# Alternating average buffers, double partial maxima and a later gate product in a binary convolution with channel attention and a state-space scan

## The chip, the cores and the metric

The kernel runs on one core of a Trainium2 chip. The metric is the device time of one execution in microseconds (us): the median of the runs, which is to be compared with the changed kernel. An image of the work takes about 100 us, and sixteen images pass one after another through the stage that the change touches.

## The reference

The input x has the shape 16 x 112 x 112 x 256 (image, row, column, channel). Two layers are added to it in turn, each computed from a group normalisation of x:

```
x = x + depthwise_3x3(sign(gn(x)), sign(kernel))          # layer 0
v = gn(x)                                                 # layer 1
gate = sigmoid(fc(mean_hw(v)) + fc(max_hw(v)))            # one value for a channel
xc   = v * gate
m    = mean_c(xc); feat = [m, max_c(xc)]                  # two maps of an image
ma   = xc * sigmoid(scan(m)); sa = xc * sigmoid(conv7x7(feat))
x = x + relu(batchnorm(ma + sa))
```

fc is a product with w1, a relu, and a product with w2. The state-space scan and the 7 x 7 convolution need the maps of whole images; the batch normalisation needs all images.

## The kernel before

An image is held with 128 channels on the partitions, in two channel halves j, and its pixels are cut into seven units of two parts. A step h of the image stage (0 to 13) is one unit in one channel half. The four engines TensorE (PE), VectorE (DVE), ScalarE (ACT) and SyncE (SP, which only issues transfers) each have a list written out by hand, `image(i)`, that runs over h. Nothing but semaphores and the order of these lists sets the order of the work.

Three pieces of work are interleaved in step h of image i:

- The convolution of image i: PE makes 18 products (taps) from `signs` (line 1440) into one of the two `turn` banks; ACT packs the result (`pack`, line 843); DVE adds it to x (`add_convolution`, line 1122) and keeps the maximum; ACT squares the sum (`square`, line 851); SP stores it (line 676).
- The loading of image i + 1: SP loads tiles of x, PE turns tiles 2h - 2 and 2h - 1 (`turn_tile`, line 1338) into the PSUM tile `tile_ps`, and ACT moves each to SBUF (`evacuate`, line 835). A tile may be moved only when the store of the same place of an earlier image has landed. PE turns the next tile only when the last is moved.
- The channel attention of image i - 1, which works on strips c behind by a fixed number of steps (a step below 0 belongs to the image before):

```
def strip_at(i, h, lag):
    s = (i - 1) * NP + h - lag
    return divmod(s, NP) if s >= 0 else None
```

With lag 3 ACT applies the gate (`apply_gate`, lines 882 and 886; for strips 2 to 9 DVE takes one half, `gate_half`, line 1199). With lag 4 DVE takes the larger of the two channel halves (`max_halves`, line 1209). With lag 5 PE sums channels (`channel_sums`, line 1373) into a `turn` bank, turns the maxima (`blocks_back`, line 1387) and ACT copies the sums out (`average`, line 900) into one of two buffers `srow`, while DVE reduces the turned maxima into `pmax` (`reduce_blocks`, line 1220). SP writes each pair of averages to HBM (`sums_out`). When all 14 strips of an image are reduced, PE turns `pmax` (`max_rows`, line 1400) and ACT copies it out (line 893).

PE starts step h + 1 only when ACT has copied the averages of the strip before out of the `turn` bank that it will write, and when DVE has made the signs of the step after next.

Between two images stands the small chain that makes the next image's mean and this image's statistics. DVE sums x, PE adds over groups (line 1344), DVE makes the mean (lines 1048 and 1049) and the first signs (line 1071). The variance, the reciprocal deviation and the inputs of the gate follow between the signs. In step 1 PE then makes `hidden` (line 1356, the product with w1), ACT its relu (line 865), PE `gate` (line 1362, the product with w2), DVE `gate_argument` (line 1178), ACT `gate_exp` (line 869) and DVE `image_gate` (line 1185 on). All these small products lie in columns 960 and above of `tile_ps`, in the same PSUM bank as the end of a turned tile.

After the sixteen images come the scan, the 7 x 7 convolution and two passes over all images, which the change leaves as they are.

Of the kernel before, what the change touches and what calls it, by code (L numbers as in the profile page):

```python
# [5 lines left out]
def binary_conv_then_gated_ssm_block(  # L6
# [77 lines left out]
    with ctx:  # L84
# [72 lines left out]
        bnsum = sb("bnsum", [P, NB, 2 * NJ])  # L157
        pmax = sb("pmax", [P, 2 * NS * TG])
        pmax_rows = sb("pmax_rows", [2 * NS * TG, P])
# [161 lines left out]

        rows_ps = max_ps[1][0:2 * NS * TG, 384:384 + P]

# [324 lines left out]
        with nc.Block() as block:  # L648
            @block.sync
            def _(sp):  # L650
# [27 lines left out]
                def sums_out(i, s):  # L678
                    sp.wait_ge(averaged, i * NP + 2 * s + 2)
                    sp.dma_start(feat_d[0, i, s * SP:(s + 1) * SP].rearrange("(a q n) -> q a n", a=2, q=4),  # L680
                                 srow[s % 2][0:P:32, :, :]).then_inc(sum_out[s % 2], 16)

# [17 lines left out]
                def first_group(h):  # L700

                    if h == 0:
                        sp.wait_ge(turned, NB * NTILE)
                        sp.wait_ge(feats_out, 16 * GI + 1)
                        for b in range(2):
                            sp.wait_ge(sum_out[b], 16 * GI * turns(b, 2, NS) + 1)
# [60 lines left out]
                for b in range(2):  # L767
                    sp.wait_ge(sum_out[b], NB * 16 * turns(b, 2, NS) + 1)

# [50 lines left out]
            def _(act):  # L820
# [69 lines left out]
                def max_rows(i):  # L890
                    act.wait_ge(rows_turned, i + 1)
                    act.wait_ge(feats_out, i * 16 + 1)
                    nc.scalar.activation(pmax_rows[:, :], rows_ps, ACT.Identity).then_inc(rows_made, 1)

                def average(i, c):
                    s, b = c // 2, c // 2 % 2
                    act.wait_ge(summed, i * NP + c + 1)
                    if c % 2 == 0:
                        act.wait_ge(sum_out[b], i * (16 * turns(b, 2, NS)) + 16 * (s // 2) + 1)
                    nc.scalar.activation(srow[b][:, c % 2, :], sum_ps(c), ACT.Identity).then_inc(averaged, 1)  # L900
# [5 lines left out]
                def image(i):  # L906
                    first, more, channels = i == 0, i + 1 < NB, i >= 1
                    for h in range(NP):
                        u, j = divmod(h, NJ)
                        last = h == NP - 1  # L910
                        if 2 <= h < NP - 1 and more:
                            evacuate(i + 1, 2 * h - 2)
                        if last and more:
                            evacuate(i + 1, NTILE - 3)
                        if h == 5 and i >= 2:
                            max_rows(i - 2)
                        pack(i, h, first)
                        if last and more:
                            evacuate(i + 1, NTILE - 2)
                            evacuate(i + 1, NTILE - 1)  # L920
                        if h == 1 and channels:
                            hidden(i - 1)
                        if (at := strip_at(i, h, 5)) and h >= 1:
                            average(*at)
                        if h >= 2 and not last and more:
                            evacuate(i + 1, 2 * h - 1)
                        if h == 0 and more:
                            evacuate(i + 1, 1)
                        if h >= 1:
                            square(i, (h - 1) // NJ, (h - 1) % NJ, first)  # L930
                        if h == NP - 2 and more:
                            evacuate(i + 1, NTILE - 4)
                        if last:
                            if i + 2 < NB:
                                evacuate(i + 2, 0)
                            square(i, NU - 1, 1, first)
                            if more and channels:
                                average(i - 1, 9)
                        if at := strip_at(i, h, 3):
                            apply_gate(*at)  # L940
                        if h == 1 and channels:
                            gate_exp(i - 1)
# [40 lines left out]
            def _(dve):  # L983
# [228 lines left out]
                def reduce_blocks(i, c):  # L1212

                    if c == 0:
                        if i >= 1:
                            dve.wait_ge(rows_turned, i)
                    for q in range(2):
                        t0, t1 = 4 * q, min(4 * q + 4, TG)
                        dve.wait_ge(max_turned, i * NRED_STEPS + 2 * c + q + 1)
                        nc.vector.tensor_reduce(pmax[:, c * TG + t0:c * TG + t1],  # L1220
                                                max_ps[q][:, 0:(t1 - t0) * P].rearrange("p (t c) -> p t c", c=P),
# [8 lines left out]
                def image(i):  # L1230
                    more, channels = i + 1 < NB, i >= 1
                    for h in range(NP):
                        u, j = divmod(h, NJ)
                        if h == 1 and channels:
                            gate_argument(i - 1)
                        if h >= 2 and u + 2 < NU:
                            make_signs(i, u + 2, j)
                        if at := strip_at(i, h, 4):
                            max_halves(*at)
                        if at := strip_at(i, h, 5):  # L1240
                            reduce_blocks(*at)
# [71 lines left out]
            def _(pe):  # L1313
                pe.wait_ge(consts_made, 2)

                def turn_tile(i, n):
# [13 lines left out]
                    else:  # L1330
                        pe.wait_ge(evacuated, i * NTILE + (n if n < NTILE - 1 else NTILE - 2))
                        if n == 1 and i >= 2:
                            pe.wait_ge(shift_made, i - 1)
                        if n == 2 and i >= 2:
                            pe.wait_ge(gexp_in, i - 1)
                    ring = turned_ps(n) if i else first_ring[n % 3]
                    for t in range(TG):
# [40 lines left out]
                def blocks_back(i, c):  # L1378

                    pe.wait_ge(maxed, i * NP + c + 1)  # L1380
                    for q in range(2):
                        if c == 0 and i >= 1 and q == 1:
                            pe.wait_ge(rows_made, i)
                        if c >= 1:
                            pe.wait_ge(reduced, i * NRED_STEPS + 2 * c + q - 1)
# [12 lines left out]
                def max_rows(i):  # L1398
                    pe.wait_ge(reduced, i * NRED_STEPS + NRED_STEPS)
                    nc.tensor.transpose(rows_ps, pmax[:, :], ident[:, :]).then_inc(rows_turned, 1)  # L1400

# [22 lines left out]
                def image(i):  # L1424
# [5 lines left out]
                    for h in range(NP):  # L1430
# [12 lines left out]
                        if u == 0:  # L1443
                            for t in range(9):
                                tap(0, t)
                                if t < 3:
                                    nc.tensor.matmul(turn[h % 2][:, 0:W], taps[:, j, t, :], above[:, t:t + W],
                                                     start=False, stop=False)
                                if t == 5 and more and (h == 1 or first):
                                    turn_tile(i + 1, h)  # L1450
# [5 lines left out]
                        else:  # L1456
                            for t in range(9):
                                if t == 5 and h == 5 and i >= 2 and more:
                                    max_rows(i - 2)
                                if t == 5 and not more:  # L1460
                                    spatial(h)
                                if t == (3 if h == last else 5) and more:
                                    turn_tile(i + 1, 2 * h - 2)
# [5 lines left out]
                        if h == 1 and channels:  # L1469
                            if more:  # L1470
                                pe.wait_ge(evacuated, (i + 1) * NTILE + 2)
                            hidden(i - 1)
# [8 lines left out]
                        if at:  # L1481
# [3 lines left out]
                            else:  # L1485
# [3 lines left out]
                                blocks_back(*at)  # L1489
                        if h == 1 and channels:  # L1490
                            gate(i - 1)
                        if 2 <= h < last and more:
# [80 lines left out]
        g2_p = scratch[:, :].bitcast(fp32)[:, G0 + NB * NS * NJ:G0 + 2 * NB * NS * NJ].rearrange("p (n j o) -> p n j o", n=2 * NS, j=NJ)  # L1573
        wsum = sb("wsum", [P, NB, 2 * NJ])
        bn = sb("bn", [P, 12, NJ])
# [453 lines left out]
```

## Time and profile before

| | |
|---|---|
| median of 3 runs | 3327.27 us (3323.25 to 3329.84) |
| profiled execution, span | 3373.7 us (no other time of it is given) |
| PE busy | 2587.4 us (77%) |
| DVE busy | 2976.3 us (88%) |
| ACT busy | 2701.0 us (80%) |
| DMA, mean over the span | 364 GB/s |

A row of the timeline gives the start, the duration, the engine, the line, the operation with its output and inputs, and in brackets how long the engine sat idle before it and what ended that. Matmul ends are modelled, so a PE row can overlap the next. L1440 is line 1440 of the kernel before. A clock of 1.00 is the full 2.4 GHz of TensorE.

### The profile page before, as it was taken

Reading aid. Unit: us, or ns where it says so; the run is one execution under the profiler, and the core shown is the slowest. Engines: PE = TensorE matmul, PEld = TensorE weight load, DVE = VectorE, ACT = ScalarE, POOL = GpSimd, SP = SyncE. Lnnn points to the kernel's source line nnn. Section 1 sums busy time; section 2 is a strip of 40 time slices with the busy share of each in tenths; the row PEclk is TensorE's granted clock in tenths of the full one; section 3 lists DMA queues with packets and bytes.
Section 4 is the critical chain, followed back from the end, with each engine's and each line's share of the span. In section 5 each row is a group of like instructions: output and inputs, shape, how many; then the busy total and the mean of one; then the engine's idle time right before and its main releaser. Section 6 shows DMA issues by size and latency. Waiting matters only on the chain. (4 is left out here: it accounts for less than half of the span.)

```text
span 3373.7 us, 50742 instructions
## 1 busy us (share of the span) xinstructions
PE 2587.4 (77%) x17105; PEld 1657.5 (49%) x17105; DVE 2976.3 (88%) x4060; ACT 2701.0 (80%) x3772; POOL 56.8 (2%) x111
## 2 busy tenths in 40 slices
PE   7899999999999999999976333333776776766676
PEld 5566666666566666665432000000555555555555
DVE  8788999889998889988886999998999899888787
ACT  6788888888888888887763888887888888877777
POOL 3000000000000000000001100000000000000000
PEclk9999999999999999999986555555877778777767
DMA  8899999999999999998755999996999999999997
GB/s 318 328 374 399 386 367 366 364 368 401 374 364 365 369 398 384 366 367 335 274 129 122 380 420 419 420 421 261 382 428 430 428 426 420 415 386 374 373 369 289
DMA packets 199056, 1227.97 MB, mean 364 GB/s; under 512 B 29792, under 2 KB 38936, under 8 KB 157644
## 3 DMA queue, kind: packets, MB, share of 16 engines
q1 hardware_dynamic: 195884, 1223.41, 91.1%
q0 software_dynamic: 2976, 2.00, 0.3%
q8 instruction: 117, 1.92, 0.2%
q14 instruction: 79, 0.65, 0.0%
HBM read 805.14 MB, written 420.17 MB: 363 GB/s over the span
## 5 line engine op out<-in xcount | busy, mean ns | idle before, releaser
L1440 PE MATMUL psum<-signs,taps 128*128 128x448 f16 x4032 | 855.4, 355 | 29.4 <-DVE signs L1071 14.4
L1554 PE MATMUL psum<-signs,picked 12*128 12x448 bf16 x896 | 334.4, 517 | 340.4 <-DMA signs<-gate_scratch 276.6
L1945 ACT ACTIVATE stage<-psum 128x512 f32<-128x512 f32 x784 | 407.5, 614 | 209.1 <-DMA out_dram<-stage 186.7
L1440 PEld LDWEIGHTS psum<-signs,taps 128*128 128x128 f16 x4032 | 386.8, 98 | 351.7 <-issue 33.8
L1965 DVE SCALAR_TENSOR_TENSOR xc<-xt,curs,psum 128x1792 f32<-128x1792 f32 x222 | 452.0, 2077 | 121.7 <-PE psum L1554 119.2
L835 ACT ACTIVATE xt<-psum 128x896 f32<-128x896 f32 x416 | 378.0, 910 | 151.8 <-PE psum L1338 128.0
L1757 DVE SCALAR_TENSOR_TENSOR xc<-xt,curs,psum 128x1792 f32<-128x1792 f32 x224 | 455.8, 2077 | 34.0 <-PE psum L1554 33.1
L1691 ACT ACTIVATE xc<-xc 128x1792 f32<-128x1792 f32 x224 | 380.0, 1697 | 95.9 <-DVE xc L1757 95.9
L1122 DVE CUSTOM_DVE_ANT_0 xt<-scratch,xt 128x896 f32<-128x896 int8 x416 | 435.7, 1084 | 14.2 <-ACT scratch L843 14.2
L1338 PE MATMUL psum<-ident,stage 128*128 128x128 f32 x3066 | 410.2, 276 | 16.4 <-DMA stage<-x_dram 10.6
L1933 ACT ACTIVATE xc<-xc,bn,curs 128x1792 f32<-128x1792 f32 x224 | 411.1, 1899 | 7.6 <-DVE xc L1965 4.2
L1910 PE MATMUL psum<-ident,last_unit 128*128 128x128 f32 x1568 | 288.0, 355 | 157.2 <-ACT stage L1945 129.3
L1910 PE MATMUL psum<-ident,signs 128*128 128x128 f32 x1568 | 285.8, 353 | 141.1 <-ACT stage L1945 123.4
L851 ACT ACTIVATE hsum<-xt,mean 128x1792 bf16<-128x1792 f32 x208 | 370.2, 1780 | 23.8 <-DVE x1max_p L1122 23.8
L1338 PEld LDWEIGHTS psum<-ident,stage 128*128 128x128 f32 x3066 | 354.5, 143 | 63.6 <-issue 24.2
L1554 PEld LDWEIGHTS psum<-signs,picked 12*128 12x128 bf16 x896 | 87.5, 118 | 548.8 <-DVE xc L1757 379.8
L1910 PEld LDWEIGHTS psum<-ident,last_unit 128*128 128x128 f32 x1568 | 255.3, 213 | 202.0 <-ACT stage L1945 167.1
L1910 PEld LDWEIGHTS psum<-ident,signs 128*128 128x128 f32 x1568 | 254.6, 212 | 186.8 <-ACT stage L1945 155.7
L1209 DVE TENSOR_TENSOR stage<-xc 128x896 f32<-128x896 f32 x224 | 243.8, 1088 | 67.5 <-ACT xc L882 54.1
L1220 DVE TENSOR_REDUCE pmax<-psum 128x4 f32<-128x512 f32 x448 | 257.7, 617 | 50.9 <-PE psum L1387 45.3
L1071 DVE SCALAR_TENSOR_TENSOR signs<-xt,mean,signs 128x896 f16<-128x896 f32 x208 | 240.3, 1155 | 7.4
L843 ACT ACTIVATE scratch<-psum,border 128x896 int32<-128x896 f32 x224 | 223.8, 999 | 21.1 <-PE psum L1440 21.0
(222 smaller groups left out, 2830.4 us busy)
## 6 DMA issues: line engine op xcount, KB each, us to landing
xt<-x_scratch SPq DMA_DIRECT2D x210, 1792.0 KB
out_dram<-stage SPq DMA_DIRECT2D x112, 1792.0 KB, 13.6
stage<-x_dram SPq DMA_DIRECT2D x219, 896.0 KB, 9.0
xc<-x_scratch SPq DMA_DIRECT2D x210, 896.0 KB, 8.2
x_scratch<-xt SPq DMA_DIRECT2D x208, 896.0 KB, 8.5
x_scratch<-last_unit SPq DMA_DIRECT2D x16, 896.0 KB, 8.9
signs<-ssm_scratch SPq DMA_DIRECT2D x14, 448.0 KB, 4.6
xc<-ssm_scratch SPq DMA_DIRECT2D x14, 448.0 KB, 5.0
```

What stands on the lines that cost most here:

```text
L835: nc.scalar.activation(dst, src, ACT.Identity, scale=XL if part else 1.0, accum_out=xsum_p[:, j, 2 * u + part:2 * u + part + 1]).then_inc( ...
L851: nc.scalar.activation(squares.rearrange("p (a n) -> p a n", a=2), unit(i, j, u), ACT.Square, scale=-1.0, bias=mean0[:, i % 2, j:j + 1], a ...
L1122: nc.vector.tensor_tensor_reduce(out=px, in0=conv, in1=px, scale=1.0 / XL if part else 1.0, scalar=-3.0e38, op0=ALU.add, op1=ALU.max, accu ...
L1338: ins = nc.tensor.transpose(ring[:, t * P:(t + 1) * P], xin[b][:, t, j * P:(j + 1) * P], ident[:, :])
L1440: return nc.tensor.matmul(turn[h % 2][:, b * 512:b * 512 + HB], taps[:, j, t, :], signs[:, j, r:r + RT // 2, dw:dw + W], start=t == 0, sto ...
L1554: last = nc.tensor.matmul(dst[:, b, :], picked[:, b * P:(b + 1) * P], gate_rows[:, s * BW:(s + 1) * BW], start=True, stop=True)
L1691: nc.scalar.activation(u, u, ACT.Square, accum_out=g2_p[:, n, j, bass.ds(it, 1)]).then_inc(squared3, 1)
L1757: nc.vector.scalar_tensor_tensor(quarters(xc[n % 2][:, j, :]), slot_quarters(s, j), curs[:, h, j:j + 1], gate_quarters(gate_ps3[n % 2]), A ...
L1910: last = nc.tensor.transpose(out_ps[k % 4][:, v * C + j * P:v * C + (j + 1) * P], block_in, ident[:, :])
L1933: nc.scalar.activation(u, u, ACT.Relu, bias=bn[:, 7, j:j + 1], scale=curs[:, h, NJ + j:NJ + j + 1]).then_inc(relu_made, 1)
L1945: nc.scalar.activation(outs[n % 2][:, 2 * k:2 * k + 2, :].rearrange("p t c -> p (t c)"), out_ps[k % 4], ACT.Identity).then_inc(staged, 1)
L1965: nc.vector.scalar_tensor_tensor(quarters(xc[n % 2][:, j, :]), slot_quarters(s, j), curs[:, h, j:j + 1], gate_quarters(gate_ps4), ALU.add, ...
```

## The change

Four things are done.

- The buffers of the averages alternate over all strip pairs of all images, not anew within each image. An image has seven pairs, so before, the last pair of one image and the first of the next used the same buffer.
- `pmax` is kept twice, by the parity of the image. `max_rows` moves from step 5 to step 6 (up to image 14; the last image keeps step 5), its output for the first images moves from the bank of `blocks_back` to columns 896 to 1023 of `tile_ps`, and tile 11 of the next image now waits until ACT has copied it out.
- In the loading, tile 1 of the next image is turned at the end of step 1 and no longer inside it; ACT moves it in step 1, behind the averages. `hidden` no longer waits for the move of tile 1. `gate` moves from the end of step 1 into step 2, ahead of tap pair 3, and waits for the move of tile 1; tile 2 moves from ahead of tap pair 5 to ahead of tap pair 7 in step 2. On DVE, `gate_argument` stands behind `max_halves` of step 1, where it stood ahead of it.
- `gate_exp` is written at the start of step 2 where it stood at the end of step 1, which is the same place in ACT's order. `wsum` of a later stage takes the memory of `weighted`.

```diff
-        pmax = sb("pmax", [P, 2 * NS * TG])
+        pmax = sb("pmax", [P, 2, 2 * NS * TG])
...
+        def rows_ps(i):
+            if i < NB - 3:
+                return tile_ps[0:2 * NS * TG, TP:TP + P]
+            return max_ps[1][0:2 * NS * TG, 384:384 + P]
...
                 def average(i, c):
-                    s, b = c // 2, c // 2 % 2
+                    g = i * NS + c // 2
+                    b = g % 2
                     act.wait_ge(summed, i * NP + c + 1)
                     if c % 2 == 0:
-                        act.wait_ge(sum_out[b], i * (16 * turns(b, 2, NS)) + 16 * (s // 2) + 1)
+                        act.wait_ge(sum_out[b], 16 * (g // 2) + 1)
...   ACT, image(i)
+                        if h == 2 and channels:
+                            gate_exp(i - 1)
...
-                        if h == 5 and i >= 2:
+                        if i >= 2 and h == (6 if more else 5):
                             max_rows(i - 2)
...
-                        if h == 0 and more:
+                        if h == (1 if channels else 0) and more:
                             evacuate(i + 1, 1)
...   DVE
-                    if c == 0:
-                        if i >= 1:
-                            dve.wait_ge(rows_turned, i)
+                    if c == 0 and i >= 2:
+                        dve.wait_ge(rows_turned, i - 1)
...
-                        if h == 1 and channels:
-                            gate_argument(i - 1)
                         if h >= 2 and u + 2 < NU:
                             make_signs(i, u + 2, j)
                         if at := strip_at(i, h, 4):
                             max_halves(*at)
+                        if h == 1 and channels:
+                            gate_argument(i - 1)
...   PE, turn_tile(i, n)
                         if n == 1 and i >= 2:
                             pe.wait_ge(shift_made, i - 1)
+                            pe.wait_ge(hid_in, i - 1)
                         if n == 2 and i >= 2:
                             pe.wait_ge(gexp_in, i - 1)
+                        if n == 11 and i >= 3:
+                            pe.wait_ge(rows_made, i - 2)
...   PE, blocks_back(i, c)
-                        if c == 0 and i >= 1 and q == 1:
+                        if c == 0 and i >= NB - 2 and q == 1:
                             pe.wait_ge(rows_made, i)
-                        if c >= 1:
+                        if i >= 1 or c >= 1:
                             pe.wait_ge(reduced, i * NRED_STEPS + 2 * c + q - 1)
...   PE, image(i)
-                                if t == 5 and more and (h == 1 or first):
+                                if t == 5 and more and first:
                                     turn_tile(i + 1, h)
...
-                                if t == 5 and h == 5 and i >= 2 and more:
+                                if t == 5 and h == 6 and i >= 2 and more:
+                                    pe.wait_ge(evacuated, (i + 1) * NTILE + 2 * h - 2)
                                     max_rows(i - 2)
...
+                                if t == 3 and h == 2 and channels:
+                                    if more:
+                                        pe.wait_ge(evacuated, (i + 1) * NTILE + 2)
+                                    gate(i - 1)
-                                if t == (3 if h == last else 5) and more:
+                                if t == (3 if h == last else 7 if h == 2 else 5) and more:
                                     turn_tile(i + 1, 2 * h - 2)
...
                         if h == 1 and channels:
                             if more:
-                                pe.wait_ge(evacuated, (i + 1) * NTILE + 2)
+                                pe.wait_ge(evacuated, (i + 1) * NTILE + 1)
                             hidden(i - 1)
...
-                        if h == 1 and channels:
-                            gate(i - 1)
+                        if h == 1 and channels and more:
+                            turn_tile(i + 1, 1)
```

## Rows read from the trace of the kernel before

**Rows 1.** The page's first line.

```profile
span 3373.7 us, 50742 instructions
```

**Rows 2.** Busy time by stretch: PE, PEld, DVE, ACT, POOL, clock, DMA share, GB/s.

```profile
200.00:1600.00 1400.00, 1324.97 (x10648) 851.39 (x10646) 1270.28 (x2455) 1203.66 (x1874) 2.50 (x2) 1.00 0.94 372
```

**Rows 3.** Waits, 200 to 1600 us: engine, line, releaser, us in total, times, longest.

```profile
ACT hsum L851 <- DVE x1max_p L1122: 18.4, 14, 4.3
...
PE psum L1362 <- ACT hid L865: 13.1, 12, 1.1
...
PE psum L1440 <- ACT hsum L900: 12.2, 29, 1.9
ACT hsum L900 <- DMA feat_scratch<-hsum: 11.7, 12, 2.4
PE psum L1440 <- DVE signs L1071: 11.2, 16, 1.5
...
PE psum L1356 <- ACT xt L835: 8.0, 7, 2.3
PE psum L1356 <- ACT last_unit L835: 7.2, 6, 2.1
PE psum L1400 <- DVE pmax L1220: 7.0, 13, 1.0
```

**Rows 4.** Timeline, DVE: the mean of images 2, 8, 9 and 15.

```profile
221.16 0.16 DVE L1048 TENSOR_SCALAR mean_low<-psum 128x2 f32<-128x2 f32 x1 [0.48 <-PE psum L1344]
...
840.97 0.16 DVE L1048 TENSOR_SCALAR mean_low<-psum 128x2 f32<-128x2 f32 x1 [0.48 <-PE psum L1344]
...
945.46 0.16 DVE L1048 TENSOR_SCALAR mean_low<-psum 128x2 f32<-128x2 f32 x1 [0.48 <-PE psum L1344]
...
1565.11 0.16 DVE L1048 TENSOR_SCALAR mean_low<-psum 128x2 f32<-128x2 f32 x1 [0.48 <-PE psum L1344]
```

**Rows 5.** Timeline, PE, image 8: gate, steps 3 and 5, max_rows, step 6.

```profile
856.55 0.60 PE L1362 MATMUL psum<-hid,w 16*128 16x1 f32 x4 [1.09 <-ACT hid L865]
...
864.30 2.08 PE L1440 MATMUL psum<-signs,taps 128*128 128x448 f16 x10 [0.24 <-ACT hsum L900]
...
878.36 2.08 PE L1440 MATMUL psum<-signs,taps 128*128 128x448 f16 x10 [0.25 <-ACT hsum L900]
881.48 0.32 PE L1400 MATMUL psum<-ident,pmax 128*98 128x128 f32 x1 [1.04 <-DVE pmax L1220]
...
888.05 2.07 PE L1440 MATMUL psum<-signs,taps 128*128 128x448 f16 x10 [1.40 <-ACT hsum L900]
```

**Rows 6.** Timeline, DVE, image 8: signs of step 2, addition of step 0, maximum.

```profile
854.88 1.16 DVE L1071 SCALAR_TENSOR_TENSOR signs<-xt,mean,signs 128x896 f16<-128x896 f32 x1
...
856.97 1.08 DVE L1122 CUSTOM_DVE_ANT_0 xt<-scratch,xt 128x896 f32<-128x896 int8 x1
...
858.71 1.09 DVE L1209 TENSOR_TENSOR stage<-xc 128x896 f32<-128x896 f32 x1 [0.57 <-DVE st L1178]
```

**Rows 7.** Timeline, ACT, image 8, steps 0 to 5.

```profile
852.41 0.92 ACT L835 ACTIVATE xt<-psum 128x896 f32<-128x896 f32 x1 [2.13 <-DMA x_scratch<-xt]
...
858.10 1.79 ACT L851 ACTIVATE hsum<-xt,mean 128x1792 bf16<-128x1792 f32 x1 [1.36 <-DVE x1max_p L1122]
...
863.81 0.34 ACT L900 ACTIVATE hsum<-psum 128x224 f32<-128x224 f32 x1
...
883.85 0.26 ACT L893 ACTIVATE pmax_rows<-psum 98x128 f32<-98x128 f32 x1
884.12 1.01 ACT L843 ACTIVATE scratch<-psum,border 128x896 int32<-128x896 f32 x1
887.55 0.36 ACT L900 ACTIVATE hsum<-psum 128x224 f32<-128x224 f32 x1 [2.42 <-DMA feat_scratch<-hsum]
```

**Rows 8.** SP's issue of step 3's store in image 8 (timeline).

```profile
877.58 0.54 SPq L676 DMA_DIRECT2D x_scratch<-xt  x1
```

**Rows 9.** DMA issues, step 3's store in image 13: KB, us to landing.

```profile
x_scratch<-xt SPq DMA_DIRECT2D x1, 896.0 KB, 9.1
```

More of the change, by code:

```diff
@@ L320, in pair @@
             return (k - 2) % NP
-        rows_ps = max_ps[1][0:2 * NS * TG, 384:384 + P]
+        def rows_ps(i):
+            if i < NB - 3:
+                return tile_ps[0:2 * NS * TG, TP:TP + P]
+            return max_ps[1][0:2 * NS * TG, 384:384 + P]
         def turned_ps(n):
@@ L680, in sums_out @@
                     sp.dma_start(feat_d[0, i, s * SP:(s + 1) * SP].rearrange("(a q n) -> q a n", a=2, q=4),
-                                 srow[s % 2][0:P:32, :, :]).then_inc(sum_out[s % 2], 16)
+                                 srow[(i * NS + s) % 2][0:P:32, :, :]).then_inc(sum_out[(i * NS + s) % 2], 16)
                 def max_out(i):
@@ L705, in first_group @@
                         for b in range(2):
-                            sp.wait_ge(sum_out[b], 16 * GI * turns(b, 2, NS) + 1)
+                            sp.wait_ge(sum_out[b], 16 * turns(b, 2, GI * NS) + 1)
                         sp.dma_start(bands_flat, bands_d).then_inc(bands_in, 16)
@@ L767, in _ @@
                 for b in range(2):
-                    sp.wait_ge(sum_out[b], NB * 16 * turns(b, 2, NS) + 1)
+                    sp.wait_ge(sum_out[b], 16 * turns(b, 2, NB * NS) + 1)
             @block.gpsimd
@@ L892, in max_rows @@
                     act.wait_ge(feats_out, i * 16 + 1)
-                    nc.scalar.activation(pmax_rows[:, :], rows_ps, ACT.Identity).then_inc(rows_made, 1)
+                    nc.scalar.activation(pmax_rows[:, :], rows_ps(i), ACT.Identity).then_inc(rows_made, 1)
                 def average(i, c):
-                    s, b = c // 2, c // 2 % 2
+                    g = i * NS + c // 2
+                    b = g % 2
                     act.wait_ge(summed, i * NP + c + 1)
                     if c % 2 == 0:
-                        act.wait_ge(sum_out[b], i * (16 * turns(b, 2, NS)) + 16 * (s // 2) + 1)
+                        act.wait_ge(sum_out[b], 16 * (g // 2) + 1)
                     nc.scalar.activation(srow[b][:, c % 2, :], sum_ps(c), ACT.Identity).then_inc(averaged, 1)
@@ L940, in image @@
                             apply_gate(*at)
-                        if h == 1 and channels:
-                            gate_exp(i - 1)
                         if i == NB - 1 and h == 6:
@@ L1219, in reduce_blocks @@
                         dve.wait_ge(max_turned, i * NRED_STEPS + 2 * c + q + 1)
-                        nc.vector.tensor_reduce(pmax[:, c * TG + t0:c * TG + t1],
+                        nc.vector.tensor_reduce(pmax[:, i % 2, c * TG + t0:c * TG + t1],
                                                 max_ps[q][:, 0:(t1 - t0) * P].rearrange("p (t c) -> p t c", c=P),
@@ L1399, in max_rows @@
                     pe.wait_ge(reduced, i * NRED_STEPS + NRED_STEPS)
-                    nc.tensor.transpose(rows_ps, pmax[:, :], ident[:, :]).then_inc(rows_turned, 1)
+                    nc.tensor.transpose(rows_ps(i), pmax[:, i % 2, :], ident[:, :]).then_inc(rows_turned, 1)
                 def spatial(h):
@@ L1489, in image @@
                                 blocks_back(*at)
-                        if h == 1 and channels:
-                            gate(i - 1)
+                        if h == 1 and channels and more:
+                            turn_tile(i + 1, 1)
                         if 2 <= h < last and more:
@@ L1573, in binary_conv_then_gated_ssm_block @@
         g2_p = scratch[:, :].bitcast(fp32)[:, G0 + NB * NS * NJ:G0 + 2 * NB * NS * NJ].rearrange("p (n j o) -> p n j o", n=2 * NS, j=NJ)
-        wsum = sb("wsum", [P, NB, 2 * NJ])
+        assert 2 * NJ * NCNT == NB * 2 * NJ
+        wsum = weighted[:, :, :, :].rearrange("p j a k -> p (j a k)").rearrange("p (b k) -> p b k", k=2 * NJ)
         bn = sb("bn", [P, 12, NJ])
```

## The prediction

> **What bounds the kernel now.** The profiled execution spans 3373.7 us [rows 1], 46 us above the median of 3327.27 of the runs; the sum below is a difference, worked out in that execution and taken off the median. The change touches only the image stage, so I read that stretch alone, first its busy times and then its waits. From 200 to 1600 us PE is busy 1325 of 1400 us at a granted clock of 1.00, DVE 1270, ACT 1204, and the DMA engines have a share of 0.94 [rows 2]. PE looks like the bound, with four engines close together. The waits of that stretch name what the change aims at: PE waits 13.1 us for the relu ahead of `gate`, 15.2 us for the move of tile 1 ahead of `hidden` (8.0 and 7.2), 7.0 us for the last reduction ahead of `max_rows`, and 12.2 us for averages, behind which ACT itself waits 11.7 us for a store from the average buffer [rows 3]. Together 47.5 us in some thirteen and a half images.
>
> The question is whether PE sets the end at those places. The third view, the timelines of image 8, says: partly. I count time from the mark, DVE's mean of the image (line 1048). Thirteen images, 2 to 14, take 1565.11 - 221.16 = 1343.95 us from mark to mark, 103.38 each; image 8 takes 104.49 [rows 4]. After the mark DVE makes signs, statistics, more signs, a maximum and a reduction without a long pause, and ends the addition of step 0 at 856.97 + 1.08 = 858.05, 17.1 us after the mark [rows 4, 6]. ACT's square of step 0 waits for it, until 858.10, and sat idle 1.36 us [rows 7]; such a wait stands 14 times in the stretch, once an image [rows 3]. From there ACT's row goes on to the averages at 863.81 (end 864.15), and PE's step 3 starts at 864.30, having waited 0.24 us for them [rows 5, 7]. So step 3 hangs on DVE and then ACT, 23.3 us after the mark, and not on PE. The same holds at step 5: 878.36, 37.4 us after the mark, again behind ACT [rows 4, 5]. Only from step 6 (888.05, behind a wait of 1.40) does PE run alone to the next mark: 945.46 - 888.05 = 57.41 us [rows 4, 5], which I take for all thirteen images. The mean image therefore spends 103.38 - 57.41 = 45.97 us from the mark to step 6.
>
> **The change, part by part.** *Steps 1 and 2.* `hidden` loses its wait for tile 1, and `gate` its wait for the relu. Tile 1 and `gate` run later: the instructions are the same, the gate's products still 0.60 us [rows 5], and the move of tile 1 no longer blocks ACT ahead of step 1's packing, where it sat 2.13 us behind a store [rows 7]. But PE's step 2 needs signs that DVE ends at 854.88 + 1.16 = 856.04 [rows 6], and step 3 needs ACT's averages, whose chain starts from DVE's addition at 858.05. The change takes nothing out of DVE ahead of that addition. So PE arrives earlier and waits for signs and averages: I put this part at 0. Its bounds are 0 and 13.1 + 15.2 = 28.3 us [rows 3]. The zero is nearest because of the 14 waits of ACT. The images with a longer wait for tile 1 may gain a few tenths; I leave that out of the sum.
>
> This is where a rule speaks for more. The rows show a PE that is idle for 47.5 us at the places the change clears [rows 3]. The Trainium skill, "Perfetto Trace Analysis", section "Optimization Strategy", says to find the gaps on the engine one optimises for and to make what they wait for start sooner; by it the sum would be all of the 47.5 us. By the rows of image 8 it is less than half. That is the first rival below.
>
> *The argument of the gate* moves behind a maximum of 1.09 us [rows 6]. Behind it in DVE's order stand a reduction, signs and the next addition; on ACT `gate_exp` waits for it, with the move of tile 2, a packing and averages queued behind; on PE tile 2 waits. In image 8: PE starts step 2 at about 856.1; ten taps take 2.08 us [rows 5], so fourteen take some 2.8; with the gate's 0.60 PE wants tile 2 at 859.5. DVE ends the maximum at 858.05 + 1.09 = 859.14 and the argument some 0.2 later. The two meet within 0.2 us. ACT reaches `gate_exp` only after the square and two gate passes, later than both. Cost 0; if it is late by more than the 0.24 us that PE waits at step 3 anyway [rows 5], the excess is paid in full.
>
> *Step 5.* `max_rows` waits there for DVE's last reduction, 1.04 us in image 8 [rows 5]; one step later that reduction is long done. The doubled `pmax` takes away the other wait, that DVE's first reduction of the next image must not overwrite what PE has still to turn. PE's product (0.32) and ACT's copy (0.26) [rows 5, 7] move into step 6, where ACT has the lighter half-gated strips. Of the product I charge 0.16 us to step 6, half of it, because matmul rows overlap; bounds 0 and 0.32. Tile 11 waits for the copy, which ACT makes some three us ahead of it: 0.
>
> *Step 6.* The wait of ACT for the average buffer goes: 2.42 us in image 8, 11.7 us in 12 images [rows 3, 7]. Its buffer is then one whose store was issued two pairs earlier. What is next? ACT. In image 8 it starts step 5's packing at 884.12, directly behind the 0.26 us copy that moves away [rows 7]. Without it the packing ends at 884.12 + 1.01 - 0.26 = 884.87, the averages 0.36 later at 885.23, and PE follows 0.14 after ACT's end (888.05 against 887.55 + 0.36): step 6 at 885.37, 44.40 us after the mark. PE alone, with its two waits gone, would be there within 0.3 us of that.
>
> The new image is then 44.40 + 0.16 + 57.41 = 101.97 us against 103.38: 1.41 us, in thirteen images 18.3 us. Images 0 and 1 have none of these waits on the path; image 15 turns no tiles, its average buffer may give one us, which I leave against the next item. The other edits (`wsum`, the place of `gate_exp`, the counts that SP waits for) change no order and no instruction: 0.
>
> *Transfers.* Step 6 now starts earlier against the stores that DVE's additions release. Step 3's store is issued at 877.58, 36.6 us after the mark [rows 4, 8], and took 9.1 us in the slowest image I read [rows 9]: landed at 45.7. ACT wants it for tile 9 at 44.4 and is done about 0.9 later, at 46.6 in the worst case; PE wants the place at 44.4 + 2.1 = 46.5. So it is just covered: 0, with a bound of about 1 us an image (13 us).
>
> **The rivals.** *All the listed idle time becomes time*: 47.5 us, so 3327 - 47 = 3280. For it speaks PE's 95%; against it the fourteen waits of ACT for DVE, once an image, which this change leaves. Chance 0.11.
>
> *The transfers take it back*: the DMA share is 0.94 over the stage [rows 2], so stores that land 1 to 1.4 us later against the compressed steps hold ACT's moves and then PE. The gain is 0 to 6 us, 3321 to 3327, no change. Against it: 57.41 us from step 6 on shows no wait for a transfer in image 8. Chance 0.13.
>
> *The gate's argument becomes the bound*, the case on the slower side. It decides from 0.24 + 1.41 = 1.65 us of lateness against my 859.5; each further microsecond costs 13. If DVE came to it three us late, for instance because the move of tile 1 holds up the gate's product behind a slow store (one held it 2.13 us here [rows 7]), the time would be 3327 + 13 x 1.35 = 3345. Against it: tile 1's place was free at 852.4, three to four us before it is now wanted. The Trainium skill, "PSUM — Partial Sum Buffer", section "PSUM bank collisions raise a hardware error", says that two engines must never touch one bank and quadrant at once, reads included; this is why tiles and gate products, which share a bank, must wait for each other whatever the columns, and no row here shows a collision. Chance 0.08.
>
> **How the numbers follow.** My forecast has 0.68: 3327.3 - 18.3 = 3309 us. Its own range is 3302 to 3316: upward if tile 9's store costs half a microsecond an image, downward if images with long waits in step 1 gain too. Over all cases I give 3294 to 3326, which holds the forecast and most of the second rival and leaves the first and third out (0.19). A measurement of this kernel can tell about 0.2%, 6.7 us, from no change. Faster by more than that: forecast and first rival, 0.79; within it: second rival, 0.13; slower: third, 0.08.
>
> **What would show it.** Right: PE's waits on line 1362 and for the last reduction at `max_rows` are gone, that of `hidden` for tile 1 too; ACT no longer waits for the store of averages; PE's wait for DVE's signs grows by about 1 us an image, from 11.2 us in the stretch [rows 3] to over 20; step 3 still starts 23.3 us after the mark and step 6 at 44 to 45; the marks are about 102.0 us apart; from step 6 to the next mark 57.4 to 57.7 us. Wrong: if step 3 starts well before 23 us, DVE and ACT did not hold it and the first rival is true; if ACT's moves wait for stores in steps 5 to 9, the second; if tile 2 or `gate_exp` waits for the argument and step 3 comes after 24 us, the third.

## The result and the profile after

The changed kernel takes 3306.32 us in the median of ten runs; the kernel before, beside it on the same chip, 3324.94. The ratio is 0.995, with a 95% interval of 0.9941 to 0.996: some 17 us faster. Forecast were 3309 us, 18.3 us less than before. A second set of runs of the changed kernel, on another chip, gave 3306.72 us and 0.9939 (0.9901 to 0.9978).

The profiled execution of the kernel before was a long one, but its extra time lies behind the images: from the mark of image 15 to the end it took 1808.6 us, the changed kernel 1757.8. So the reading keeps to the images, whose time repeats to 0.4 us in two profiles of the changed kernel (1327.02 and 1326.61). The mark is still DVE's mean of the image, now on line 1053. DVE's timeline, images 2, 8, 9 and 15:

```profile
224.84 0.16 DVE L1053 TENSOR_SCALAR mean_low<-psum 128x2 f32<-128x2 f32 x1 [0.48 <-PE psum L1351]
...
837.51 0.16 DVE L1053 TENSOR_SCALAR mean_low<-psum 128x2 f32<-128x2 f32 x1 [0.47 <-PE psum L1351]
939.31 0.16 DVE L1053 TENSOR_SCALAR mean_low<-psum 128x2 f32<-128x2 f32 x1 [0.47 <-PE psum L1351]
...
1551.86 0.16 DVE L1053 TENSOR_SCALAR mean_low<-psum 128x2 f32<-128x2 f32 x1 [0.48 <-PE psum L1351]
```

Images 2 to 14 take 1551.86 - 224.84 = 1327.02 us, against 1343.95 before [rows 4]: 16.9 us less, 102.08 an image. That is about the gain in the median, so the gain lies in this stage. The busy times from 200 to 1600 us, in the columns of [rows 2]:

```profile
200.00:1600.00 1400.00, 1341.82 (x10743) 857.58 (x10745) 1283.41 (x2485) 1216.44 (x1890) 2.50 (x2) 1.00 0.95 376
```

The waits of the same stretch, in the columns of [rows 3] (a q behind an engine's name is its sequencer, which reads the engine's list):

```profile
PE psum L1447 <- DVE signs L1076: 28.6, 42, 1.5
ACT hsum L855 <- DVE x1max_p L1127: 27.6, 18, 3.9
...
ACT xt L839 <- DMA x_scratch<-xt: 13.0, 12, 1.5
...
PE psum L1447 <- ACT hsum L905: 8.3, 28, 1.2
...
ACT last_unit L839 <- DMA x_scratch<-last_unit: 2.8, 4, 0.9
...
PE psum L1407 <- DVE pmax L1224: 1.9, 1, 1.9
PE psum L1357 <- DVEq L1147: 1.7, 5, 0.7
```

Of the 47.5 us that the change aimed at, PE's waits for the relu and for tile 1 are gone, and that for the last reduction is left once, in the last image. ACT no longer waits for a store of averages. PE's waits for averages fall from 12.2 to 8.3 only: what is left stands at steps 3 and 5, 0.24 us each, and in the last image. In place of the cleared waits PE waits for DVE's signs, 28.6 us against 11.2, and ACT longer for DVE's addition, 27.6 against 18.4: PE comes earlier to places where DVE is not ready. The signs and the waits for averages that stay are most of the difference between 47.5 and 16.9. All waits of PE that the two profiles list in this stretch add up to 72.1 us before and 55.4 after, 16.7 less.

PE's timeline of image 8: the first taps of step 2 behind a wait for signs, `gate`, tile 2, steps 3, 5 and 6, `max_rows`; beside it DVE's argument of the gate and ACT's square of step 0:

```profile
852.65 1.31 PE L1447 MATMUL psum<-signs,taps 128*128 128x448 f16 x6 [0.64 <-DVE signs L1076]
853.89 0.60 PE L1369 MATMUL psum<-hid,w 16*128 16x1 f32 x4
...
855.97 0.93 PE L1345 MATMUL psum<-ident,stage 128*128 128x128 f32 x7
...
860.85 2.08 PE L1447 MATMUL psum<-signs,taps 128*128 128x448 f16 x10 [0.24 <-ACT hsum L905]
...
874.91 2.08 PE L1447 MATMUL psum<-signs,taps 128*128 128x448 f16 x10 [0.24 <-ACT hsum L905]
...
881.79 2.07 PE L1447 MATMUL psum<-signs,taps 128*128 128x448 f16 x10
...
883.70 0.27 PE L1407 MATMUL psum<-ident,pmax 128*98 128x128 f32 x1
```

```profile
855.54 0.15 DVE L1183 TENSOR_SCALAR st<-psum 128x2 f32<-128x2 f32 x1
```

```profile
854.65 1.79 ACT L855 ACTIVATE hsum<-xt,mean 128x1792 bf16<-128x1792 f32 x1 [1.51 <-DVE x1max_p L1127]
```

Step 3 starts 23.34 us after the mark, step 5 37.40, as before [rows 5]; step 6, without a wait, 44.28; from there to the next mark it is 57.52. Over the thirteen images step 6 comes at 44.48 in the mean (forecast 44.40) and the rest takes 57.60 (forecast 57.57, which is 57.41 and 0.16 for the product of `max_rows`).

Eight images have step 3 at 23.3 or 23.4; in five (3, 4, 6, 10 and 14) it comes at 23.65 to 24.20, and they take 102.2 to 102.7 us. Image 4, ACT's move of tile 0 and then PE's small product and step 3 (mark at 428.96):

```profile
431.71 0.92 ACT L839 ACTIVATE xt<-psum 128x896 f32<-128x896 f32 x1 [1.45 <-DMA x_scratch<-xt]
```

```profile
434.87 0.39 PE L1357 MATMUL psum<-st,groups 128*128 128x4 f32 x2 [0.72 <-DVEq L1147]
...
453.16 2.08 PE L1447 MATMUL psum<-signs,taps 128*128 128x448 f16 x10 [0.24 <-ACT hsum L905]
```

ACT waits 1.45 us for the store that frees the place of the tile; its square, DVE's statistics and PE's product are late behind it, and so is the image. Images 12 and 13 (102.2 and 102.0 us) lose their time behind step 6: ACT's move of tile 9 waits there for its store, 1.29 and 1.08 us. Image 12 (mark at 1245.19):

```profile
1290.61 0.92 ACT L839 ACTIVATE xt<-psum 128x896 f32<-128x896 f32 x1 [1.29 <-DMA x_scratch<-xt]
```

### The profile page after: what moved, and what is told of

It is laid out like the page before. It is cut to its first block and busy times, and to the rows that moved or that the text cites. A ratio compares the mean times of both kernels' runs of the same rounds, so it can differ in the third digit from the quotient of the medians.

```text
span 3309.6 us, 50798 instructions
## 1 busy us (share of the span) xinstructions
PE 2563.5 (77%) x17105; PEld 1643.5 (50%) x17105; DVE 2972.7 (90%) x4060; ACT 2702.1 (82%) x3772; POOL 57.2 (2%) x111
## 5 line engine op out<-in xcount | busy, mean ns | idle before, releaser
L1923 PE MATMUL psum<-ident,last_unit 128*128 128x128 f32 x1568 | 281.2, 349 | 149.6 <-ACT stage L1958 118.8
```

Of the source, the lines that this page charges most:

```text
L1923: last = nc.tensor.transpose(out_ps[k % 4][:, v * C + j * P:v * C + (j + 1) * P], block_in, ident[:, :])
```

## The experiments

In the table "images" is the time of images 2 to 14 from mark to mark, read like the 1327.02 above. Ratios are against the kernel before on the same chip. A is the alternating average buffers, R the rows (double `pmax`, `max_rows` in step 6), G the gate moves of steps 1 and 2. Of each part only the lines that carry it are shown; the others are as in the change.

| kernel | images, us | ratio (95%) |
|---|---|---|
| before | 1343.95 | 1 |
| A | 1348.93 | 1.001 (0.9972 to 1.0048) |
| R | 1347.67 | 1.0036 (1.001 to 1.0061) |
| G | 1340.75 | 1.0002 (0.9975 to 1.0028) |
| A and R | 1334.43 | 0.9961 (0.9933 to 0.999) |
| A and G | 1333.88 | 0.9951 (0.9938 to 0.9964) |
| R and G | 1344.38 | 1.0001 (0.9961 to 1.004) |
| A, R and G (the change) | 1327.02; 1326.61 | 0.995; 0.9939 |

### One part alone

A alone:

```diff
-                    s, b = c // 2, c // 2 % 2
+                    g = i * NS + c // 2
+                    b = g % 2
...
-                        act.wait_ge(sum_out[b], i * (16 * turns(b, 2, NS)) + 16 * (s // 2) + 1)
+                        act.wait_ge(sum_out[b], 16 * (g // 2) + 1)
```

> The kernel before with the alternating average buffers alone. Theory (steps 1 and 2 are held by DVE and then ACT, step 6 starts behind whichever of max_rows' reduction and the store of the averages comes last): the store wait of ACT at step 6 goes, max_rows at step 5 still waits for the reduction until 40.2 us after the mark, step 6 follows 5.2 later at 45.4; 5 to 8 us less than before. Rival (the gain of the whole change is spread over its parts as the idle time of PE that each clears, 28 : 7 : 12): 4 us less.

Eight images take 102.59 to 102.96 us, as expected, but five (6, 7, 9, 11 and 14) take 105.28 to 105.71. Image 7, the move of tile 1 on ACT, and PE around `hidden`; then the granted clock (the column before the last two) in two stretches:

```profile
751.10 0.92 ACT L835 ACTIVATE last_unit<-psum 128x896 f32<-128x896 f32 x1 [3.88 <-DMA x_scratch<-last_unit]
```

```profile
752.16 0.25 PE L1357 MATMUL psum<-fc_in,w 128*16 128x2 f32 x4 [2.46 <-ACT last_unit L835]
...
753.34 1.75 PE L1388 MATMUL psum<-ident,stage 128*128 128x128 f32 x7
...
756.18 3.82 PE L1441 MATMUL psum<-signs,taps 128*128 128x448 f16 x10
```

```profile
748.00:755.00 7.00, 4.54 (x36) 2.59 (x34) 6.64 (x15) 3.90 (x6) 0.00 (x0) 0.85 0.42 175
755.00:762.00 7.00, 6.85 (x30) 3.91 (x29) 5.47 (x12) 5.35 (x11) 0.00 (x0) 0.66 0.83 294
```

PE waits 2.46 us for tile 1, which the gate moves would have taken out of its way, and then runs at 1.2 GHz: the ten taps take 3.82 us where they take 2.08 elsewhere. So what A gains in step 6 is lost again in step 1: the thirteen images take 5.0 us more than before, where 5 to 8 less were expected.

R alone:

```diff
-        pmax = sb("pmax", [P, 2 * NS * TG])
+        pmax = sb("pmax", [P, 2, 2 * NS * TG])
...
-                                if t == 5 and h == 5 and i >= 2 and more:
+                                if t == 5 and h == 6 and i >= 2 and more:
+                                    pe.wait_ge(evacuated, (i + 1) * NTILE + 2 * h - 2)
                                     max_rows(i - 2)
```

> The kernel before with the doubled partial maxima and max_rows in step 6 alone. Theory: PE no longer waits at max_rows, but the averages of step 5 still wait for the store from the same buffer, whose time does not change, so step 6 starts where it did (46.0 us after the mark in the mean); 2 us less to 2 us more than before. Rival (gain in proportion to cleared idle time): 2.5 us less; (each cleared microsecond counts): 7 us less.

The wait for the reduction is gone and the wait for averages takes its place. In image 8 it is long enough to bring the clock down (the taps take 3.13 us); that image is 106.01 us long. In image 11, 105.69 us long, the clock falls behind a wait of 2.50 us at `hidden`. Step 6 comes at 46.02 in the mean, as expected, but with these two images the sum is 3.7 us above that of before, where at most 2 were expected. Image 8:

```profile
888.23 3.13 PE L1444 MATMUL psum<-signs,taps 128*128 128x448 f16 x10 [2.39 <-ACT hsum L903]
```

G alone:

```diff
-                        if h == 0 and more:
+                        if h == (1 if channels else 0) and more:
                             evacuate(i + 1, 1)
...
+                                if t == 3 and h == 2 and channels:
+                                    if more:
+                                        pe.wait_ge(evacuated, (i + 1) * NTILE + 2)
+                                    gate(i - 1)
...
-                        if h == 1 and channels:
-                            gate(i - 1)
+                        if h == 1 and channels and more:
+                            turn_tile(i + 1, 1)
```

> The kernel before with the moves of hidden, tile 1, gate and the gate's argument alone. Theory: step 3 still starts 23.3 us after the mark, behind DVE's addition and ACT; PE's waits of step 1 turn into waits for signs; 0 to 3 us less than before, from the few images that had waited long for tile 1. Rival (in proportion): 10 us less; (each cleared microsecond counts): 28 us less.

Step 3 comes at 23.3 in nearly all images (23.94 in image 2, 23.50 in image 5), and steps 5 and 6 then wait as before: 3.2 us gained, and nothing that the runs can tell. No part alone brings a gain that can be measured, and R alone is a little slower by its interval.

### Two parts

A and R, without the gate moves:

> The kernel before with average buffers and partial maxima, without the gate's moves. Theory: step 6 starts 44.4 us after the mark except in the three or four images that wait long for tile 1; 13 to 18 us less than before, more than the two parts alone add up to, because either wait hid behind the other. Rival (in proportion): 7 us less.

The images take 9.5 us less than before, where 13 to 18 were expected. Step 6 comes at 45.00 in the mean, half a microsecond later than with all three. Here too the reason stands at `hidden`, once an image, 0.65 to 1.72 us; image 4:

```profile
440.71 0.25 PE L1361 MATMUL psum<-fc_in,w 128*16 128x2 f32 x4 [1.72 <-ACT xt L838]
```

A and G, without the rows:

> The kernel before with average buffers and the gate's moves, without the change of the partial maxima. Theory: step 3 at 23.3 us after the mark in every image, max_rows waits until 40.1, step 6 at 45.3, marks 102.7 apart, 1335 us for images 2 to 14, and TensorE's clock stays at its upper level because PE no longer waits two microseconds ahead of hidden. Rival (the falls of the clock seen with the average buffers alone come from something else): falls of the clock in several images again, with 105 us for such an image.

Images are 102.51 to 102.53 us where no store is late, and the granted clock is 1.00 in all thirteen, where it fell in five with A alone; the theory on the clock holds. Step 6 comes at 45.1, behind the wait that is left:

```profile
877.20 0.32 PE L1402 MATMUL psum<-ident,pmax 128*98 128x128 f32 x1 [0.61 <-DVE pmax L1221]
```

In the traces the rows are worth 1333.88 - 1327.02 = 6.9 us on top. The medians, from different chips, differ by only 2.4 to 2.8 us (3309.16 against 3306.72 and 3306.32); which of the two is nearer the truth stays open.

R and G, with the average buffers as before:

> The kernel before with the doubled partial maxima, the turn of the maxima in step 6 and the later gate product, but with the average buffers as before. Theory (the parts are links of one chain, each hidden while another is left): the store of averages still holds ACT ahead of step 6, as in the run with the rows alone; step 3 comes at 23.3 us after the mark, step 6 at 45.3 to 46, and images 2 to 14 take 1338 to 1342 us, no less than with the gate moves alone (1340.8). Rival (each part has a worth of its own that adds): the turn of the maxima was worth 6.9 us on top of the other two, so with the gate moves it gives 1340.8 - 6.9, some 1334.

The theory holds and the rival does not: 1344.38 us, no less than with G alone. It is above the 1338 to 1342 expected; image 2 alone is 105.68, with a fall of the clock. In image 10 the store of averages holds ACT, and ACT holds PE's step 6 (46.4 us after the mark):

```profile
1097.21 0.36 ACT L904 ACTIVATE hsum<-psum 128x224 f32<-128x224 f32 x1 [1.98 <-DMA feat_scratch<-hsum]
```

```profile
1097.71 2.07 PE L1446 MATMUL psum<-signs,taps 128*128 128x448 f16 x10 [2.03 <-ACT hsum L904]
```

### The changed kernel, altered

DVE made lighter ahead of the addition:

```diff
+                        width = 32 if c == 9 and i < NB - 2 else P
...
-                                                max_ps[q][:, 0:(t1 - t0) * P].rearrange("p (t c) -> p t c", c=P),
+                                                max_ps[q][:, 0:(t1 - t0) * P].rearrange("p (t c) -> p t c", c=P)[:, :, 0:width],
```

> The changed kernel, with the reduction of strip 9 (DVE, ahead of the addition of step 0) taken over 32 of 128 columns of each block, so its maxima leave out three quarters of that strip; the order is the same and DVE reaches the addition some 0.7 us earlier. Theory (DVE's chain, then ACT's, holds step 3): step 3 starts at about 22.6 us after the mark instead of 23.3, the marks are about 101.4 us apart, 1318 us for images 2 to 14 instead of 1327. Rival (PE itself sets step 3, the new waits for signs and averages are harmless): step 3 and the marks stay where they are, 1327 us.

Measured 0.9937 (0.9892 to 0.9981) of before and 1317.23 us for the images. In image 8 the mark is at 829.89 and step 3 comes 22.63 later:

```profile
852.52 2.08 PE L1448 MATMUL psum<-signs,taps 128*128 128x448 f16 x10 [0.24 <-ACT hsum L905]
```

Step 3 is 0.7 us earlier, and undisturbed images take 101.1 instead of 101.8. DVE's row ahead of that addition is what holds the first half of an image. The medians cannot confirm the size: the interval of this ratio holds the 0.995 of the change.

The argument of the gate made late:

```diff
-                        if h == 1 and channels:
-                            gate_argument(i - 1)
                         if at := strip_at(i, h, 5):
                             reduce_blocks(*at)
...
+                        if h == 1 and channels:
+                            gate_argument(i - 1)
```

> The changed kernel with the gate's argument moved further back on DVE, behind the reduction and the signs of step 1, 2.9 us later. Theory (the argument has about 0.7 us of room before it delays step 3): tile 2 waits for it on PE, step 3 starts about 2.2 us later, 1327 + 29 = 1356 us for images 2 to 14, slower than the kernel before. Rival (ACT and DVE have more room there): step 3 under 0.5 us later, under 1334 us.

Slower, as expected, and by more: 1.0082 (1.0067 to 1.0097), and 1377.15 us for the images, 50 more than the changed kernel. The waits of the stretch, PE in image 8, and the clock behind the wait:

```profile
PE psum L1345 <- DVEq L1184: 36.6, 13, 2.8
```

```profile
878.15 1.70 PE L1447 MATMUL psum<-signs,taps 128*128 128x448 f16 x8
882.66 1.73 PE L1345 MATMUL psum<-ident,stage 128*128 128x128 f32 x7 [2.81 <-DVEq L1184]
884.18 1.70 PE L1447 MATMUL psum<-signs,taps 128*128 128x448 f16 x4
```

```profile
882.00:886.00 4.00, 3.34 (x15) 2.10 (x19) 3.78 (x9) 1.59 (x5) 0.00 (x0) 0.57 1.00 387
```

In every one of the thirteen images PE waits 2.8 us for the argument and then runs at 1.2 GHz for a while: turning tile 2 takes 1.73 us, not 0.93, and four taps take as long as eight did ahead of the wait. An image is 3.9 us longer, more than the wait of 2.81.

Fewer bytes on the queues:

```diff
-                    sp.dma_start(xg[ring(i, c)], x1_d[i, :, c, :, :]
+                    nj = 1 if i < NB - 2 and i >= 1 else NJ
+                    sp.dma_start(xg[ring(i, c)][:, 0:nj, :], x1_d[i, :, c, 0:nj, :]
```

> The changed kernel, with the load of the strips of the image before cut to one of the two channel halves for images 1 to 13 (the other half of these strips is left out: old contents of the buffer are worked on in its place; instructions of the compute engines are the same). It takes a sixth of the image stage's bytes off the queues. Theory (after the change the images over 101.8 us are those in which a store lands late, so transfers still take something): the wait of ACT for the store at the mark goes, all images take 101.3 to 101.8, and images 2 to 14 take 1317 to 1323 us instead of 1327. Rival (the order of compute alone sets the length of an image, and the waits at the mark are filled time): late images stay, and the sum stays at 1325 to 1330.

0.9918 (0.9888 to 0.9948). DVE's marks of images 2 and 15, and the busy times of a stretch (DMA share 0.88, where it is 0.95 in the changed kernel):

```profile
222.23 0.16 DVE L1054 TENSOR_SCALAR mean_low<-psum 128x2 f32<-128x2 f32 x1 [0.48 <-PE psum L1352]
...
1545.39 0.16 DVE L1054 TENSOR_SCALAR mean_low<-psum 128x2 f32<-128x2 f32 x1 [0.48 <-PE psum L1352]
```

```profile
225.00:1545.00 1320.00, 1273.73 (x10232) 818.58 (x10229) 1214.71 (x2347) 1156.51 (x1806) 1.81 (x2) 1.00 0.88 318
```

All thirteen images take 101.77 to 101.80 us, 1323.16 together, and no wait of ACT for a store is left in them. The theory holds, at the upper end of its range: late stores take 3.5 to 3.9 us of the change's gain, and an image of 101.78 waits for none. How long a store of x takes to land from 200 to 1600 us (KB, median us), first here, then in the changed kernel:

```profile
x_scratch<-xt SPq DMA_DIRECT2D x178, 896.0 KB, 6.1
```

```profile
x_scratch<-xt SPq DMA_DIRECT2D x177, 896.0 KB, 9.4
```

ACT made lighter in steps 3 to 6, DVE heavier:

```diff
-            return i < NB - 2 and 2 <= c < 10
+            return i < NB - 2 and 0 <= c < 10
...
-            return 8 * i + c - 1
+            return 10 * i + c - 0 + 1
...
-                    if c == 2:
+                    if c == 0:
```

> The changed kernel with DVE also gating one half of strips 0 and 1, which takes 1.03 us a strip from ACT in steps 3 and 4 and gives DVE 0.74. Theory (ACT's row from the addition of step 0 on holds steps 4 to 6): step 5 starts at about 37.0 us after the mark instead of 37.4, step 6 at 43.7 instead of 44.3, 1320 us for images 2 to 14 instead of 1327. Rival (DVE and the stores behind its additions are the next bound): tile 9's move waits for the store of step 3, and the time is 1327 us or more.

> The changed kernel with DVE gating a half of strips 0 and 1 as well, once more, beside the changed kernel itself. Theory (ACT is the engine that is late in steps 3 to 6, and DVE has room there): undisturbed images take 101.27 us, half a microsecond less than 101.80, and the median is 3 to 8 us under that of the changed kernel. Rival (DVE is the bound, so that work moved to it costs): the median is the same or longer.

The second time the changed kernel ran beside it, with this expectation:

> The changed kernel unaltered, beside the other three on one chip, so that their medians can be set against it. Expected: 0.995 of the kernel before; undisturbed images of 101.3 to 101.8 us, and 102.2 to 102.7 in those where ACT's move of tile 0 at the mark waits for a store.

The lighter ACT gave 0.9937 (0.9918 to 0.9956) the first time, with 1324.18 us for the images where 1320 were expected. The second time it gave 0.9912 (0.9881 to 0.9943), a median of 3302.64 against 3306.72, and 1324.26 us. The changed kernel beside it had undisturbed images of 101.78 us, as expected, and late ones of 101.9 to 103.3, a wider range than expected. In the lighter version an undisturbed image takes 101.27 us with step 5 at 36.98 and step 6 at 43.75, so ACT did hold these steps. But 13 times the half microsecond would be 6.9 us, and only 2.4 stay in the trace. ACT's waits for stores, and tile 9 in image 8:

```profile
ACT xt L839 <- DMA x_scratch<-xt: 21.2, 18, 2.2
```

```profile
875.22 0.92 ACT L839 ACTIVATE xt<-psum 128x896 f32<-128x896 f32 x1 [1.30 <-DMA x_scratch<-xt]
```

ACT's waits for such stores rise to 21.2 us, against 6.7 in the changed kernel beside it and 13.0 in its first profile. This version is the fastest of those that do all the work, by 4 us in the median and 2.4 in the trace over the changed kernel beside it, which is less than the runs tell apart with certainty: the intervals of the two ratios overlap.

## Why the prediction was right

*Where the image hangs* was read rightly. Step 3 hangs on DVE's addition and then on ACT: it stays at 23.3, and moves by 0.7 when DVE is 0.7 us lighter. Step 6 hangs on ACT through step 5: PE starts it without a wait, 6.88 us behind step 5, which waits for ACT's averages; with the lighter ACT it comes half a microsecond earlier. Forecast were 44.40 and 0.16 for the product, measured 44.28 at best and 44.48 in the mean. The rest of an undisturbed image grew by 0.11, from 57.41 to 57.52. The sum, 18.3 us, came out as 16.9. Two small misses offset each other in part: an undisturbed image is 101.80 us and not 101.97, 2.2 us over thirteen, and late stores took back more than that.

*Steps 1 and 2*, "I put this part at 0", is the step that was sized wrongly. Alone, the gate moves give 3.2 us in the trace, and on top of A and R 7.4 (1334.43 - 1327.02). The sum was right all the same because it held these microseconds under another name: it set step 6 to 44.40 for all images, worked out from image 8 without its waits, while the 45.97 that it replaced is a mean over images, four of which had a late step 3. That was luck, for in words the prediction left the gain of these images out. With A and R alone step 6 comes at 45.00. So of 1.49 us from 45.97 to 44.48 the gate moves bring 0.52; steps 5 and 6 bring the other 0.97.

*Steps 5 and 6.* The terms do not add. Without A the others bring nothing, since the store of averages stands behind both; without G the compressed image meets the store of tile 1 earlier and waits there; with A and one more part 9.5 to 10.1 us are gained. A difference taken for one part depends on what is left standing.

*The argument of the gate* at 0 was right, and its margin as narrow as said: forecast to meet within 0.2 us, measured to end at 855.69 for a PE that wants tile 2 at 855.97. The third rival's mechanism is real, as the late argument shows. Its price was too low: it counts 13 us for each microsecond of lateness, the wait alone, and each image became 3.9 us longer behind a wait of 2.81, with the clock at 0.57 around its end. That the clock makes up the whole difference was not separated.

*Transfers* at 0 were off by 3.5 to 3.9 us, inside their bound of 13. The place was in part another one: mostly the move of tile 0 at the mark, which makes step 3 late, some 2.5 of these microseconds. Tile 9, which the prediction called just covered, waits for its store in images 12 and 13 of the changed kernel (1.29 and 1.08 us), and again in the version with the lighter ACT, which comes to it half a microsecond earlier.

*The first rival*, all 47.5 us, is refuted by where the idle time went: PE's wait for signs grew by 17.4 us. The 47.5 us were also too many by 6.6: of the 12.2 us of waits for averages in them only 5.6 stood at step 6 of images 2 to 14, and the others in waits of at most 0.25 us at steps 3 to 5, which the change does not aim at, and in the last image. The Trainium skill, "Perfetto Trace Analysis", section "Optimization Strategy", says how to find what a gap waits for; in this trace the 47.5 us of listed gaps returned a third of their length.

## What to carry to other kernels

Price a stage by its floor: find which engine would hold each step if the listed wait were gone, and count from there, not from the idle time. Where several waits stand in one chain, change them together before judging any: here no part alone gave a gain that could be measured, and the three together gave 17 us. When a stage gets shorter, look at the transfers that must land inside it, since the next gain may come back as a wait for a store.

## What the runs showed of the hardware

A wait of PE can cost more than its length. In the stretch around such a wait the granted clock went from 1.00 to means of 0.57 to 0.85, which is time at 1.2 GHz: behind a wait of 2.81 us in all thirteen images of the kernel with the late argument, and behind waits of 1.85 to 2.46 us in five images of A alone, one of them behind the 2.46 us shown; these images are 2.7 to 3.1 us longer than the 102.6 of an undisturbed one, longer wait and lower clock together. The kernel before has one such image in its profile (image 6: a wait of 2.32 us ahead of `hidden`, and 0.76 in the seven microseconds around it). It is not the length alone: a wait of 2.03 us at step 6 of image 10 (R and G) left the taps behind it at 2.07 us, and in image 9 of the kernel before the clock stayed at 1.00 around a wait of 2.08 us at `hidden`. In the changed kernel the longest wait of PE in images 2 to 14 is 0.72 us (1.34 in its second profile), and the clock stays at 1.00 throughout. What share of the gain in the median comes from falls that no longer happen was not separated.
